# Score low products on 64 rows each, every second scaling of the last head pair on ScalarE, last norm's statistics in two passes

## The edit

There are three parts. First, the high queries' products are as before; the low queries are multiplied only with the high keys, from 64 rows: keys 0 to 511 on the head's own partitions, keys 512 to 1023 on the other half's, for which a DMA copies the high keys into a new tile AK2. The product of the two low parts is left out. Second, item 1 and the odd items of the last head pair (9 of 64) are scaled by ScalarE, behind the split of the item two before. Third, VectorE's last addition also sums the row, ScalarE squares the row less its mean and sums that, and the last norm uses these in place of bn_stats and bn_aggr.

```diff
@@ -75,6 +75,7 @@
     neg_col = const("neg_col", [P, 1], F32)
     stats = const("stats", [P, NT, 6], F32)
     mv = const("mv", [P, NT, 2], F32)
+    out_sum, neg_mean, squares = (const(n, [P, NT], F32) for n in ("out_sum", "neg_mean", "squares"))
     ve, rstd, inv, sq = (const(n, [P, NT], F32) for n in ("ve", "rstd", "inv", "sq"))
     bq0 = const("bq0", [P, KT], F32)
     bk0 = const("bk0", [P, KT], F32)
@@ -244,6 +245,7 @@
     AQH = arena("AQH", [P, 2, N], F32R, 48)
     AQL = arena("AQL", [P, 2, N], F32R, 56)
     AK = arena("AK", [P, 2, 2, N], F32R, 64)
+    AK2 = arena("AK2", [P, 2, HALF], F32R, 80)
     AV = arena("AV", [P, 2, 2, NT, P], F32R, 88)
     APH = arena("APH", [P, NT, HALF], F32R, 104)
     APL = arena("APL", [P, NT, HALF], F32R, 120)
@@ -313,6 +315,15 @@
     B = stage_semaphores("att1", "bq scaled q_ps q_hi q_lo k_ps k_hi k_lo v_ps v_f vt_ps v_hi v_lo s_ps mx exp rden norm "
                          "cx_hi cx_lo y_ps yfree x_saved", q_twice=2, t_ps=2, t_hi=2, t_lo=2, pv_ps=2)
     F = stage_semaphores("fin", "scaled n1 beta done out")
+    k_twice = A["stored"]
+    row_mean, row_squares = A["m1"], A["m2"]
+    normalised_act = A["rden"]
+    by_act = [1] + list(range(2 * NT * (KT - 1) + 1, 2 * NT * KT, 2))
+
+    def act_items(i):
+
+        return sum(j <= i for j in by_act)
+
 
 
     wq = {0: a["L0_gnn_Wq"], 1: a["L1_ffn_Wq"]}
@@ -499,6 +510,12 @@
                 sp.dma_start(f(t[DH:P, 0, q]), f(t[0:DH, 0, q])).then_inc(B["q_twice"][half], 16)
                 sp.dma_start(f(t[0:DH, 1, q]), f(t[DH:P, 1, q])).then_inc(B["q_twice"][half], 16)
 
+        def keys_twice(hp):
+            wait(B["k_hi"], 4 * hp + 4)
+            for h in range(2):
+                r, other = slice(h * DH, (h + 1) * DH), slice((1 - h) * DH, (2 - h) * DH)
+                sp.dma_start(f(AK2[other, hp % 2, :]), f(AK[r, hp % 2, h, HALF:N])).then_inc(k_twice, 16)
+
         for j in range(4):
             att_load(0, j)
         for t in range(0, NT, 2):
@@ -507,12 +524,14 @@
         for j in range(3):
             att_load(1, j)
         queries_twice(0, 0)
+        keys_twice(0)
         queries_twice(0, 1)
         for hp in range(KT - 1):
             att_load(hp + 1, 3)
             if hp + 2 < KT:
                 for j in range(3):
                     att_load(hp + 2, j)
+            keys_twice(hp + 1)
             queries_twice(hp + 1, 0)
             queries_twice(hp + 1, 1)
         wait(B["q_ps"], 2 * KT)
@@ -667,6 +686,8 @@
                 split(u, u // 4, j, j, scaled=hp if j == 1 else None)
 
         def normalise(i):
+            if i in by_act:
+                return
             wait(B["rden"], i + 1)
             gp.tensor_scalar(AP_[:, i % 4, :], AP_[:, i % 4, :], rden[:, i % 4:i % 4 + 1], None,
                              ALU.mult).then_inc(B["norm"], 1)
@@ -1000,6 +1021,11 @@
                 copy(APH[:, 4 * half:4 * half + 4, (i % 4) * P:(i % 4 + 1) * P],
                      PS[:, 4 + half, :].rearrange("p (k q) -> p k q", k=4), B["t_hi"][half])
 
+        def head_normalise(i):
+            act.wait_ge(B["rden"], i + 1)
+            act.activation(AP_[:, i % 4, :], AP_[:, i % 4, :], Identity,
+                           scale=rden[:, i % 4:i % 4 + 1]).then_inc(normalised_act, 1)
+
         def context_hi(g):
             hp, c, h = g // 4, (g // 2) % 2, g % 2
             act.wait_ge(B["pv_ps"][1], g + 1)
@@ -1027,7 +1053,11 @@
                 i = 2 * NT * hp + m
                 if i + 2 < 2 * NT * KT:
                     head_exp(i + 2)
+                if i == 0:
+                    head_normalise(1)
                 head_hi(i)
+                if i and i + 2 in by_act:
+                    head_normalise(i + 2)
                 if m % 4 == 1 and i > 1:
                     context_hi(i // 4 - 1)
                 if hp + 1 < KT:
@@ -1044,6 +1074,14 @@
         context_hi(4 * KT - 1)
 
         moe(3, 1)
+        act.activation(squares[:, 0:1], ones16[:, 0:1], ACT.Sqrt).then_inc(row_squares, 1)
+        act.wait_ge(row_squares, NT + 1)
+        for t in range(NT):
+            act.wait_ge(row_mean, NT + t + 1)
+            if t >= 2:
+                act.wait_ge(row_squares, NT + t)
+            act.activation(BX[:, t % 2, :], XN[:, t, :], ACT.Square, bias=neg_mean[:, t:t + 1],
+                           accum_out=squares[:, t:t + 1]).then_inc(row_squares, 1)
         root(5)
 
 
@@ -1067,8 +1105,14 @@
 
             done = turn * (2 * NT + 4) + 2 * t1 + 4 * ((turn > 2) + (turn > 3) + (t0 > 0))
             part = slice(t0, t1)
-            v.wait_ge(LN["dve"], done)
-            v.tensor_scalar(ve[:, part], mv[:, part, 1], 1e-5, None, ALU.add).then_inc(LN["var"], 1)
+            if turn == 5:
+                done -= 2 * NT
+                v.wait_ge(LN["dve"], done)
+                v.wait_ge(row_squares, 2 * NT + 1)
+                v.tensor_scalar(ve[:, part], squares[:, :], 1.0 / D, 1e-5, ALU.mult, ALU.add).then_inc(LN["var"], 1)
+            else:
+                v.wait_ge(LN["dve"], done)
+                v.tensor_scalar(ve[:, part], mv[:, part, 1], 1e-5, None, ALU.add).then_inc(LN["var"], 1)
             if turn == 2 and t0 == 0:
                 diagonal(0)
                 diagonal(1)
@@ -1552,7 +1596,13 @@
                     between(t)
 
             if which == 1:
-                add_tiles(0, NT, 5 * (2 * NT + 4) + 8, lambda t: None)
+                for t in range(NT):
+                    v.wait_ge(M["acc"], NT + t + 1)
+                    v.wait_ge(M["y_in"][t // 2], 16 * (CHOICES[0] + K_))
+                    v.tensor_tensor_reduce(acc[:, t, :], YT[0][:, t, :], acc[:, t, :], 1.0, 0.0, ALU.add, ALU.add,
+                                           out_sum[:, t:t + 1]).then_inc(M["added"], 1)
+                    v.wait_ge(M["added"], 2 * NT + t + 1)
+                    v.tensor_scalar(neg_mean[:, t:t + 1], out_sum[:, t:t + 1], -1.0 / D, None, ALU.mult).then_inc(row_mean, 1)
                 return
 
             def counts_between(t):
@@ -1757,8 +1807,13 @@
 
             norm_root(turn)
             for t in range(NT):
-                v.scalar_tensor_tensor(out=XN[:, t, :], in0=XN[:, t, :], scalar=mv[:, t, 0:1], in1=g_row,
-                                       op0=ALU.subtract, op1=ALU.mult).then_inc(F["scaled"], 1)
+                if turn == 5:
+                    v.wait_ge(row_mean, NT + t + 1)
+                    v.scalar_tensor_tensor(out=XN[:, t, :], in0=XN[:, t, :], scalar=neg_mean[:, t:t + 1], in1=g_row,
+                                           op0=ALU.add, op1=ALU.mult).then_inc(F["scaled"], 1)
+                else:
+                    v.scalar_tensor_tensor(out=XN[:, t, :], in0=XN[:, t, :], scalar=mv[:, t, 0:1], in1=g_row,
+                                           op0=ALU.subtract, op1=ALU.mult).then_inc(F["scaled"], 1)
                 if t:
                     v.wait_ge(F["scaled"], before + t)
                     v.scalar_tensor_tensor(out=dst[:, t - 1, :], in0=XN[:, t - 1, :], scalar=rstd[:, t - 1:t], in1=add(t - 1),
@@ -2118,14 +2173,20 @@
             if m % 8 == 0:
                 pe.wait_ge(B["q_twice"][m // 8], 64 * hp + 64)
             q = slice(t * P, (t + 1) * P)
-            for lhs in (AQH, AQL):
-                for n in range(2):
-                    got = pe.matmul(PS[:, 2 * (i % 2) + n, :], lhs[:, h, q], AK[:, hp % 2, h, n * HALF:(n + 1) * HALF],
-                                    start=lhs is AQH, stop=lhs is AQL)
+            for n in range(2):
+                pe.matmul(PS[:, 2 * (i % 2) + n, :], AQH[:, h, q], AK[:, hp % 2, h, n * HALF:(n + 1) * HALF], start=True, stop=False)
+            if m == 0:
+                pe.wait_ge(k_twice, 16 * NT + 32 * hp + 32)
+            r, other = slice(h * DH, (h + 1) * DH), slice((1 - h) * DH, (2 - h) * DH)
+            pe.matmul(PS[:, 2 * (i % 2), :], AQL[r, h, q], AK[r, hp % 2, h, 0:HALF], start=False, stop=True)
+            got = pe.matmul(PS[:, 2 * (i % 2) + 1, :], AQL[other, h, q], AK2[other, hp % 2, :], start=False, stop=True)
             got.then_inc(B["s_ps"], 1)
 
         def head_transposes(i):
-            pe.wait_ge(B["norm"], i + 1)
+            if i in by_act:
+                pe.wait_ge(normalised_act, NT + act_items(i))
+            else:
+                pe.wait_ge(B["norm"], i + 1 - act_items(i))
             for half in range(2):
                 if i:
                     pe.wait_ge(B["t_lo"][half], i)
```

## The program it belongs to

```python
def _L1_ffn_ref(x, ...):                       # x: 1 x 1024 x 512, 8 heads of 64
    q = (x @ Wq + bq).reshape(B, S, NH, dh)
    k = (x @ Wk + bk).reshape(B, S, NH, dh)
    v = (x @ Wv + bv).reshape(B, S, NH, dh)
    scores = jnp.einsum('bqhd,bkhd->bhqk', q, k) / jnp.sqrt(jnp.float32(dh))
    attn = jax.nn.softmax(scores, axis=-1)
    ctx = jnp.einsum('bhqk,bkhd->bqhd', attn, v).reshape(B, S, D)
    x = _layernorm(x + ctx @ Wo + bo, g1, beta1)
    ...                                        # one of 8 experts for each row: moe
    return _layernorm(x + moe, g2, beta2)
```

## The kernel as it stood

| what | value |
|---|---|
| time, median of 3 runs | 983.98 us (983.9 to 984.09) |
| profiled execution, its own time | 987.7 us |
| its span | 984.8 us |
| busy in the span: PE, DVE, ACT, POOL | 84%, 75%, 50%, 37% |
| POOL L671, scaling of one item | 2,849 ns, x64 |
| ACT L992, exponential of one item | 1,117 ns, x64 |
| DVE L1268, a tensor_tensor_reduce of 128x1024 | 1,224 ns, x8 |
| DVE L1686, maximum of one item | 1,219 ns, x64 |
| granted TensorE clock, share of full speed | 0.936 |

### Profiler output for the unedited kernel

The page is one execution under the profiler, slowest core; times in us unless marked ns, Lnnn a source line. Parts: engine busy times, 40 slices in busy tenths (PEclk is TensorE's granted clock), DMA queues, the critical chain, the costliest instruction groups (busy, mean ns, idle before and its releaser), DMA issues.

```text
span 984.8 us, 13432 instructions
## 1 busy us (share of the span) xinstructions
PE 827.7 (84%) x4363; PEld 649.7 (66%) x4363; DVE 734.8 (75%) x1475; ACT 491.2 (50%) x891; POOL 359.8 (37%) x242
## 2 busy tenths in 40 slices
PE   2998999889756998599999889999999988556980
PEld 2776786367545887488888767677777766335760
DVE  7898988987996554993317677877877787897648
ACT  3266876545463554223131565666666565553440
POOL 2000000000304453014333375886876767504430
PEclk9999999989967999799999999999999999867995
DMA  5120000073153445442111400100100320463334
GB/s 166 33 35 1 1 2 0 2 262 102 59 223 93 137 148 212 172 139 76 54 44 64 123 17 22 44 22 22 33 1 22 111 83 1 178 239 95 120 128 161
DMA packets 56018, 84.78 MB, mean 86 GB/s; under 512 B 9056, under 2 KB 31840, under 8 KB 55568
## 3 DMA queue, kind: packets, MB, share of 16 engines
q1 hardware_dynamic: 49872, 64.01, 20.0%
q0 software_dynamic: 6080, 19.93, 6.2%
HBM read 57.18 MB, written 22.54 MB: 81 GB/s over the span
## 4 chain that ended last, share of the span: by engine, by line
PE 57%; DVE 32%; issue 5%; ACT 3%; DMA 3%; SPq 0%; POOL 0%; DVEq 0%; POOLq 0%; ACTq 0%
PE PS L340 38%; PE PS L2134 4%; PE PS L2149 3%; DVE neg_max L1686 3%; DVE APL L1054 3%; PE PS L2148 3%; PE PS L2123 2%; DVE late_columns L1250 2%; PE PS L1805 2%; DVE stats L1062 1%; PE PS L1972 1%; DVE W2L L1054 1%; DVE early_columns L1250 1%; DMA YT<-expert_rows 1%; DVE XN L1760 1%
## 5 line engine op out<-in xcount | busy, mean ns | idle before, releaser
L671 POOL TENSOR_SCALAR AP__209<-AP__209,rden 128x1024 f32<-128x1024 f32 x64 | 182.1, 2849 | 73.9 <-DVE rden L1691 72.4
L1054 DVE TENSOR_TENSOR APL<-PS,APH 128x512 fp32r<-128x512 f32 x128 | 83.1, 680 | 41.0 <-ACT APH L703 40.8
L703 ACT ACTIVATE APH<-PS 128x512 fp32r<-128x512 f32 x128 | 72.2, 599 | 63.7 <-PE PS L2134 39.2
L639 POOL MEMSET b<- 72x1024 f32 x1 | 1.0, 953 | 235.5 <-DVE neg_max L1268 235.5
L1686 DVE TENSOR_REDUCE neg_max<-PS 128x1 f32<-128x1024 f32 x64 | 78.0, 1219 | 9.5 <-PE PS L2123 9.0
L340 PE MATMUL PS<-XTH,WH 128*128 128x512 f32 x224 | 80.7, 407 | 4.9 <-DVE XTL L1054 3.8
L2134 PE MATMUL PS<-ident,AP__209 128*128 128x128 f32 x512 | 70.7, 279 | 12.7 <-DVE APL L1054 11.1
L2134 PEld LDWEIGHTS PS<-ident,AP__209 128*128 128x128 f32 x512 | 58.4, 142 | 29.8 <-issue 16.1
L340 PE MATMUL PS<-XTL,WH 128*128 128x512 f32 x224 | 77.8, 394 | 0.0
L340 PE MATMUL PS<-XTH,WL 128*128 128x512 f32 x224 | 77.6, 393 | 0.0
L992 ACT ACTIVATE AP__209<-PS,neg_max 128x1024 f32<-128x1024 f32 x64 | 71.5, 1117 | 9.3 <-DVE neg_max L1686 8.8
(11 more groups left out here) (328 smaller groups left out, 2305.0 us busy)
## 6 DMA issues: line engine op xcount, KB each, us to landing
YT<-expert_rows SPq DMA_DIRECT2D x12, 512.0 KB, 7.5
counts<-CT SPq DMA_DIRECT2D x8, 512.0 KB, 4.8
W1R<-in_L_ffn_w SPq DMA_DIRECT2D x8, 512.0 KB, 4.7
W2R<-in_L_ffn_w SPq DMA_DIRECT2D x8, 512.0 KB, 5.3
normalised<-XN SPq DMA_DIRECT2D x2, 2048.0 KB, 7.5
CG<-counts SPq DMA_DIRECT2D x8, 512.0 KB, 3.9
RAW<-in_L_gnn_W SPq DMA_DIRECT2D x16, 256.0 KB, 2.8
W1R<-in_L_ffn_W SPq DMA_DIRECT2D x8, 512.0 KB, 6.8
```

The source lines that it names most:

```text
L671: gp.tensor_scalar(AP_[:, i % 4, :], AP_[:, i % 4, :], rden[:, i % 4:i % 4 + 1], None, ALU.mult).then_inc(B["norm"], 1)
L703: act.activation(dst, src, Copy, **kw).then_inc(s, 1)
L1054: v.tensor_tensor(dst, src, f(hi), ALU.subtract).then_inc(s, 1)
```

## Timing with the edit

Run time went up by 0.55%.

The change took 989.88 us (median of 6 runs, 988.63 to 992.78); the kernel before took 983.87 us beside it (6 runs, 982.49 to 984.09). The ratio is 1.0055 with a 95% interval of 1.0041 to 1.007: slower by about 6 us where 13 us less were forecast.

What follows compares the result with a forecast made beforehand. TensorE was taken to bound attention's first three head pairs, and the round through maximum, exponential, GpSimd's scaling and transposes the last. Sum: 984.0 - 7 (scores) - 4 (last pair) - 2.3 (norm) + 0.7 (key copies), about 971 us, range 964 to 981.

Steps and rivals of the forecast that it cites:

- all three savings of the sum: Forecast gains: 7 us in the first three head pairs, 4 us in the last pair, 2.3 us in the last norm.
- if they overlap, the pair costs about 0.25 us where it cost 0.46 us: Attention scores: an item's two low matmuls on different rows and banks run at once, saving 0.2 us an item.
- 9.6 us over the first 48 items, of which I count 7: First three head pairs: 0.2 us an item saved; only 7 us counted, since VectorE and the shared bank hold some items.
- Scaling every second item on ScalarE takes about 1.1 us there for 2.85 us on GpSimd: Last head pair: faster scaling shortens the awaited round through GpSimd, at the price of later exponentials; with shorter scores 4 us.
- The last norm, 2.3 us less,: Last norm: about 0.9 us a tile, rstd chain ending at 969.4 instead of 971.72; the 10 us of scaling behind stay.
- The copies of the keys, under 1 us: At the start: key copies wait behind ScalarE's high parts and cost under 1 us, entered as 0.7 us.
- The other side named in the prediction: Attention scores: halves run serially, row switches drain 0.15 us twice an item, 19 us more less 5, 998 us; slower 0.08.

## Review

### Why the prediction was wrong

It was wrong in direction: 971 us forecast (964 to 981), 989.88 us measured. The 19 us between them come from all three savings of the sum. By the times, the scores' part alone cost 3.6 us where 7 us less were counted, the scaling on ScalarE about 1.7 us where 4 us less were counted, and the last norm gave nothing where 2.3 us less were counted.

**The main cause is the change between 128 and 64 rows, twice in every item.** The step that failed is "if they overlap, the pair costs about 0.25 us where it cost 0.46 us". They do overlap: their starts lie within 0.01 us. But the low pair starts 0.54 us after the first high product for 0.46 us, occupies 0.43 us and not 0.25 us, and leaves the next transposes 0.06 us longer. What the traces show beside it is that the weight loads on either side are no longer hidden behind running matmuls: they start together with the work that uses them, where they started 0.23 us ahead. Whether it is the load itself that has to wait, or the engine that first empties, they do not tell apart. The same stay on 64 rows without overlap made an item's scores 1.37 us for 1.02 us, so it costs 0.35 us and the overlap gives back 0.23 us; with both, 1.14 to 1.15 us. Not all of the 0.43 us is a border: behind one matmul of 64 rows the next work came after 0.32 us, so the two at once took 0.11 us longer than one, for a reason that was not tested. With the scores' part alone the kernel took 987.56 us against 984.01 us, ratio 1.0050 (1.0032 to 1.0067), most of the whole change's 1.0055. Its trace shows about 2.1 us of this in the first three head pairs, and 1.5 to 1.9 us in the experts' stage behind attention, at a granted clock of 0.82 for 0.84, which was not explained.

"TensorE: Matmul & The Clock Gate" of the Trainium skill, Part 3, says that a weight load overlaps with matmuls in flight only when its row group differs. By that rule, the trace agrees at the borders and on the same 64 rows: the load of 64 rows did not start while a matmul of 128 rows ran, and two matmuls on the same 64 rows started 0.34 us apart. Between matmuls of 128 rows it does not agree: their loads are hidden on the same rows, at 0.23 us a step, and there the measurement decides. The start distance of about 4 ns between tiles that the same section of that page of the Trainium skill gives agrees as well, with 703.18 and 703.19 us here. The prediction took "TensorEngine Tiling (Array Packing)", Tiling Modes, to mean independent halves; they ran at once, and most of the price lay at the borders.

**"9.6 us over the first 48 items, of which I count 7"** was too much even for a free overlap. With one matmul of 128 rows fewer an item, and no change of rows, TensorE had 3.5 us less to do in a middle pair and the pair was 1.05 us shorter, 3 us over three pairs; the kernel took 980.32 us for 984.61 us, 4.3 us less. A busy share of 38.39 of 40 us did not mean that each saved microsecond counts.

**"Scaling every second item on ScalarE takes about 1.1 us there for 2.85 us on GpSimd", with the shorter scores 4 us.** The duration was right (1.15 us) and the chain was wrong. GpSimd had the rows of the last pair ready 0.8 to 4.1 us before TensorE wanted them. ScalarE's order was what counted: its scaling stood ahead of the evacuation of the context (the product with the values), on which the output matmul and the next scores wait. The last pair took 3.1 us more by this in the trace. With the scaling behind that evacuation the longer steps went away (4.85 to 4.14 us, 3.65 to 2.69 us) and the kernel, without the scores' part, went from 985.93 us (984.01 us for the kernel before beside it) to 983.06 us (984.61 us). What the scaling gained there was nothing: the pair is then as long as without it. Shorter scores do not help this pair either: it took 55.3 us with the short ones and 55.3 us with the long ones.

**The last norm, 2.3 us less,** was right for its stage in the trace: from the first addition to the first scaling 9.24 us for 11.69 us, with 0.86 us a tile where 0.9 us was said. In the times it is missing: the kernel with the norm's part alone gave a ratio of 1.0000 (0.9985 to 1.0015), which leaves no room for 2.4 us, and where they went is not shown. The norm together with the scaling put behind the evacuation gave 0.9983 (0.9966 to 0.9999).

**The copies of the keys, under 1 us:** from the first scores to the first transpose 7.71 us for 7.27 us, so 0.4 us at most.

**The other side named in the prediction** was a drain at each change of rows, of 0.15 us, with the halves one behind the other, and 998 us. The two changes of rows cost about 0.24 us an item (0.09 us in, 0.15 us out and at the first transpose) where 0.30 us was said, so this side had the place of the loss right; but the halves ran at once and the waits for other engines absorbed about half, so the scores' part lost 3.6 us and not 19 us.

### What to carry to other kernels

Two half-height matmuls at once saved one matmul's time here against the same two one behind the other, but a stay on half the rows costs the hidden weight loads at both ends and between matmuls on the same rows: here 0.35 us against 0.23 us. Whether it pays where many such pairs follow each other before the full height comes back was not tried here.

Before work is moved from a slow engine to a fast one, look for when the consumer started against when the slow engine was done (here 0.8 to 4.1 us of slack), and then at what stands behind the new instruction in the fast engine's order. The cheapest test of what a saving in a busy stage is worth is to leave out that much work: here three tenths of it counted.

### What the runs showed that was not expected

- On the same 64 rows two matmuls of 512 columns started 0.34 us apart, on 128 rows 0.23 us apart.
- Going back and forth between weights of 128 and of 64 columns, with 128 rows in both, cost nothing: in the multiplication with the values such matmuls start 0.23 us apart (694.02, 694.25, 694.49 us in the kernel before). The change of rows is what cost time.
- The transposes behind a 64-row matmul begin with a bare load, one beside which no matmul runs, and take 1.09 us for 1.03 us.
- The experts' stage took 99.5 to 99.9 us or 101.3 to 101.8 us with the same work, at a granted clock of 0.84 or 0.82 over the stage, and 31 to 32 us or 37 us of it at half clock.
